# A mixture of experts behind a graph layer: gated results split into three bf16 parts and summed over tokens by bf16 products

## The chip, the core and the metric

The kernel runs on one core of a Trainium2 chip. The metric is the time of one execution on the device in microseconds (us), lower is better. A core has a TensorE (PE) for matrix products, with its weight loads shown apart (PEld), a VectorE (DVE), a ScalarE (ACT), a GpSimd (POOL), a SyncE (SP) that issues most transfers, and 16 DMA engines.

## The reference

625 nodes with 256 features go through a graph layer and then through a mixture of 64 experts, of which each node takes the best two. Only the second part is touched here:

```
logits = xf @ Wr + br
topk_logits, topk_idx = top_k(logits, 2)
gates = softmax(topk_logits, axis=1)
for e in range(64):
    h = relu(xf @ W1[e] + b1[e])          # 256 -> 512
    y = h @ W2[e] + b2[e]                 # 512 -> 256
    out = out + combine[:, e:e + 1] * y   # combine holds the gates
x = x + out
```

All of it is in fp32.

## The kernel before, in words

The graph layer, the layer norm, the router and the tables of chosen tokens come first, up to about 90 us. The tables give each expert slots for 32 tokens; a *unit* is four experts, so 128 slots. `slot_tok` holds the token of each slot and `slot_gate` its gate, one column for each unit. 16 regular units are followed by one unit (number 16) for experts that got more than 32 tokens; its weights are chosen at run time. A loop for still more such units exists and is skipped with these inputs.

In the loop over units TensorE does, for unit `c`:

- `hidden` (line 1208): 16 products of 32 x 256 x 512 into bank 1, four experts side by side.
- `combine` of unit `c - 1`, its first two tiles of tokens (line 1237).
- `hidden_T` (line 1215): four transposes of the hidden values, copied out of bank 1 by VectorE (`copy_hidden`, line 918).
- `combine` of unit `c - 1`, the other three tiles.
- `rows_T` (line 1201): transposes of the gathered rows of unit `c + 1`.
- `second_bias` (line 1220) and `result` (line 1227): the second layer into bank 3. In front of it VectorE adds the first bias (line 912) and ScalarE applies relu (line 579).

`combine` adds the results of 128 slots to the tokens they belong to. The 625 tokens are five tiles of 125; for each tile the *pick* matrix has a row for each slot and a column for each token of the tile, with the slot's gate where the token is the slot's own and zero elsewhere (`make_pick`, line 922, VectorE). The product of pick and results is added up over all units in banks 5 to 7. ScalarE copies the results out of bank 3 into `ys` (line 583). For the last regular unit, 15, the order differs: its `combine` is done as a whole ahead of `hidden` of unit 16. After the last `combine` VectorE adds the node values (line 987) and three queues store the output.

Each engine works through its own list in written order, with semaphores between them. The weights come over SyncE's queue in pairs of experts: 11 pairs of buffers for each layer. Nine are filled from the start, the others as the memory of the graph layer becomes free. A pair's first-layer buffer is loaded again once `hidden` of its unit is over (line 349), its second-layer buffer once `result` is over (line 352). Unit 16 has four loads of 512 KB for each layer (lines 382 and 385).

Of the kernel before, what the change touches and what calls it, by code (L numbers as in the profile page):

```python
# [38 lines left out]
PARTS = 3  # L39
# [23 lines left out]
def gnn_moe(nc, x, src, dst, ew, W1, b1, g1, be1, W2, b2, g2, be2, eps, Wr, br, F1, fb1, F2, fb2, out):  # L63
    ctx = ExitStack()
    with ctx:
# [6 lines left out]
        def region(name, words, tensors):  # L72
# [3 lines left out]
            def cut(*wanted):  # L76
# [85 lines left out]

        (Q,), (HIg,), (pick,) = region("windows", 2 * NODES, [
            [([EP, 2, BATCH * COLS], BF16)],
            [([NP, PARTS, TOPK * NT, ALL_UNITS], BF16)],
            [([128, 2, NT, NP], FP32)]])

# [10 lines left out]

        (e_src, e_dst, e_f, vec, brow), (Sel, slm, LO, HI, HIt), (hr, hn, iota_t) = region("edge_rows", 2361, [
            [([EROWS, EP], I32), ([EROWS, EP], I32), ([EROWS, 6, EP], FP32), ([NVEC, 128], FP32), ([1, EXPERTS], FP32)],  # L180
            [([NP, TOPK, NT, EXPERTS], FP32), ([NP, NT, EXPERTS], FP32),
             ([NP, TOPK * NT, 128], FP16), ([NP, TOPK * NT, ALL_UNITS], FP16),
             ([NP, TOPK * NT, ALL_UNITS], FP16)],
            [([128, 2, 4, 128], FP32), ([128, 2, HID], FP32), ([128, NODES + 1], FP16)]])

# [107 lines left out]
        s_g2 = sem("result_done")  # L293
        s_yc = sem("result_copied")
        s_it = sem("token_numbers_made")
        s_pk = sem("pick_matrix_ready")
# [7 lines left out]
        def total(t):  # L304

            return ps[5 + t // 2][0:NP, (t % 2) * D:(t % 2 + 1) * D]

# [107 lines left out]
        def _(pool):  # L415
# [59 lines left out]
            for c in range(MAIN):  # L475
                if c >= XG:
                    pool.wait_ge(s_xt, c - XG + 1)
                gather(c % XG, idx[:, c:c + 1])
                if SELS <= c - 2:
                    pool.wait_ge(s_g2, c - 2 - SELS + 1)  # L480
                    select(c - 2)
                if c == 1:
                    pool.wait_ge(s_gp, 1)
                    pool.iota(iota_t[:, 0:NODES].rearrange("p (t n) -> p t n", t=NT), pattern=[[1, NT], [NT, NP]], base=1, channel_multiplier=0,
                              allow_small_or_imprecise_dtypes=True).then_inc(s_it, 1)
# [18 lines left out]
        def _(act):  # L504
# [75 lines left out]

            def copy_result(c, par):
                act.wait_ge(s_g2, c + 1)
                act.activation(ys[:, par, :], ps[3][:, par * D:(par + 1) * D], ACT.Copy).then_inc(s_yc, 1)  # L583

            copy_rows(0, 0)
            for c in range(MAIN):
                if c >= 2:
                    act.wait_ge(s_g2, c - 1)
                relu(c, c % 2)
                if c + 1 < MAIN:  # L590
                    if c >= 1:
# [4 lines left out]
                copy_result(c, c % 2)  # L596

            any_over = act.value_load(oflag[0:1, 1:2], min_val=0, max_val=1)
            with act.If(any_over):
                with act.Fori(1, OVER_UNITS) as j:  # L600
                    used = act.value_load(oflag[0:1, bass.ds(j, 1)], min_val=0, max_val=1)
                    with act.If(used):
# [4 lines left out]
                        act.wait_ge(s_cb, c + 2)  # L607
                        copy_result(c, 0)
                        act.nop()
# [6 lines left out]
        def _(dve):  # L616
# [332 lines left out]
            dve.wait_ge(s_it, 1)  # L949
            for c in range(MAIN):  # L950
                copy_hidden(c, c % 2)
                if c >= 1:
# [4 lines left out]
                if c >= 2:  # L957
                    dve.wait_ge(s_cb, c - 1)
                make_pick(c % 2, slot_tok[:, c:c + 1], slot_gate[:, c:c + 1])
                if 2 <= c < 11:  # L960
                    overflow_table(c - 2)
                if c == 11:
                    dve.wait_ge(s_ovr, 1)
                    over_biases(0)
            any_over = dve.value_load(oflag[0:1, 1:2], min_val=0, max_val=1)
            with dve.If(any_over):
                with dve.Fori(1, OVER_UNITS) as j:
                    used = dve.value_load(oflag[0:1, bass.ds(j, 1)], min_val=0, max_val=1)
                    with dve.If(used):
# [6 lines left out]
                        dve.wait_ge(s_b1o, j * 2)  # L976
                        make_pick(0, over_tok[:, 0:1], over_tok[:, 1:2])
                        copy_hidden(c, 0)
                        bias_hidden(c, b1o[:, :, :])
                        dve.wait_ge(s_cb, c + 3)  # L980
                        dve.memset(over_tok[:, :], 0.0).then_inc(s_b1o, 1)
# [11 lines left out]
        def _(pe):  # L993
# [255 lines left out]
            for c in range(MAIN):  # L1249
                par = c % 2  # L1250
                if c == UNITS:
                    combine(c - 1, (c - 1) % 2)
                for pair in (2 * c, 2 * c + 1):
                    pe.wait_ge(s_w1[pair % PAIRS], loads(pair))
                pe.wait_ge(s_xtc, c + 1)
                hidden(c, par)
                if 1 <= c < UNITS:
                    combine(c - 1, (c - 1) % 2, range(2))
                hidden_T(c, par)
                if 1 <= c < UNITS:  # L1260
                    combine(c - 1, (c - 1) % 2, range(2, NT))
# [58 lines left out]
```

## Time and profile before

| what | value |
|---|---|
| three runs | 238.48 us median, 237.61 to 239.52 |
| profiled execution, its own time | 236.72 us |
| its span | 235.0 us |
| TensorE busy | 198.3 us (84%) |
| VectorE busy | 99.2 us (42%) |
| ScalarE busy | 43.0 us (18%) |
| GpSimd busy | 27.2 us (12%) |
| DMA over the span | 76.69 MB, mean 326 GB/s |
| `combine` (line 1237) | 170 instructions, 43.6 us busy |
| `make_pick` (line 922) | 17 operations, 597 ns each |
| copy of the hidden values (line 918) | 17 operations, 692 ns each |
| copy of the results (line 583) | 17 operations, 383 ns each |

The span is the time from the first to the last recorded instruction; the time of an execution is 1.72 us more. Busy shares are means over stages with different limits, so the chain of waits and the transfers have to be read stage by stage. TensorE's instructions overlap, so that the busy time of a group is more than its share of the path. An fp32 product is shown as two instructions.

### The profile page before, as it was taken

The page shows a single profiled execution, that of the slowest core. Times are in us where ns is not written, and L with a number is a line of the kernel's source. Part 1 is how long each engine was busy: PE and PEld are TensorE (multiplying, and loading weights), DVE is VectorE, ACT ScalarE, POOL GpSimd, SP SyncE. Part 2 cuts the span into 40 slices and gives each one's busy share as a digit, 9 for nine tenths or more (in the row PEclk, how much of TensorE's full clock was granted, in tenths as well). Part 3 has the DMA queues.
Part 4 walks back from the last instruction along what each step waited for, and adds up shares of the span by engine and source line. Part 5 has one row for each costly group of instructions (what it writes and reads, how often), then busy time and mean ns, then how long its engine had stood idle before and what let it go on. Part 6 is the DMA issues. An engine that isn't in the chain of part 4 may idle for free.

```text
span 235.0 us, 4295 instructions
## 1 busy us (share of the span) xinstructions
PE 198.3 (84%) x1677; PEld 131.2 (56%) x1678; DVE 99.2 (42%) x292; ACT 43.0 (18%) x96; POOL 27.2 (12%) x58
## 2 busy tenths in 40 slices
PE   4767966998779966799999999999999985949863
PEld 1656844676678953365566555665556642626342
DVE  3999944057863770332434423344123320303022
ACT  2005223022334000120221202212022102101010
POOL 5100000000000018402221022210220000000000
PEclk9999997799998898899999999999999999999999
DMA  4999999999411425799999999999999999999403
GB/s 104 298 409 406 410 409 407 409 410 408 178 48 74 172 56 199 191 370 390 418 409 411 409 409 408 414 416 418 409 409 409 406 410 410 407 418 417 186 1 112
DMA packets 21596, 76.69 MB, mean 326 GB/s; under 512 B 2341, under 2 KB 3055, under 8 KB 21574
## 3 DMA queue, kind: packets, MB, share of 16 engines
q1 hardware_dynamic: 20304, 73.26, 79.5%
q0 software_dynamic: 816, 2.23, 3.0%
q10 hardware_dynamic: 452, 0.90, 1.2%
q8 instruction: 15, 0.25, 0.4%
q14 instruction: 9, 0.06, 0.1%
HBM read 75.08 MB, written 1.30 MB: 325 GB/s over the span
## 4 chain that ended last, share of the span: by engine, by line
PE 70%; DVE 15%; issue 6%; ACT 4%; DMA 2%; SPq 0%; DVEq 0%; POOLq 0%; ACTq 0%
PE banks L1237 17%; PE banks L1227 14%; PE banks L1208 13%; PE banks L1103 6%; PE banks L1215 4%; PE banks L1220 4%; PE banks L1059 2%; PE banks L1046 2%; DVE onehot_sources L713 2%; PE banks L1201 2%; PE banks L999 2%; DMA xn_or_hT<-xf_rows,idx 2%; PE banks L1135 1%; DMA edge_rows<-in_edge_weight 1%; DVE st L792 1%
## 5 line engine op out<-in xcount | busy, mean ns | idle before, releaser
L918 DVE COPY edge_rows<-banks 128x512 f32<-128x512 f32 x17 | 11.8, 692 | 80.8 <-PE banks L1208 80.8
L1237 PE MATMUL banks<-adjacency,windows 128*125 128x256 f32 x170 | 43.6, 389 | 1.3 <-ACT adjacency L583 1.3
L1237 PEld LDWEIGHTS banks<-adjacency,windows 128*125 128x125 f32 x170 | 29.5, 188 | 17.8 <-issue 14.8
L1208 PE MATMUL banks<-w_ring,onehot_sources 128*32 128x512 f32 x224 | 31.9, 621 | 7.5 <-issue 6.9
L1227 PE MATMUL banks<-w_ring,edge_rows 128*32 128x256 f32 x448 | 30.9, 382 | 0.7 <-ACT edge_rows L579 0.7
L469 POOL DMA_INDIRECT xn_or_hT<-xf_rows,idx x17 | 18.1, 1067 | 89.9 <-PE banks L1201 54.7
L579 ACT ACTIVATE edge_rows<-nT_xw 128x512 f32<-128x512 f32 x17 | 10.7, 631 | 75.9 <-DVE nT_xw L912 75.9
L1227 PEld LDWEIGHTS banks<-w_ring,edge_rows 128*32 128x32 f32 x448 | 14.8, 109 | 12.4 <-issue 5.4
L1208 PEld LDWEIGHTS banks<-w_ring,onehot_sources 128*32 128x32 f32 x224 | 8.3, 112 | 19.2 <-issue 17.5
L912 DVE TENSOR_TENSOR nT_xw<-banks,b1T 128x512 f32<-128x512 f32 x16 | 11.1, 691 | 14.5 <-PE banks L1215 14.5
L999 PE MATMUL banks<-ident 128*128 128x128 f32 x114 | 15.8, 298 | 0.0
L1046 PE MATMUL banks<-onehot_sources 125*128 125x60 bf16 x240 | 11.4, 214 | 4.9 <-DVE onehot_sources L713 3.4
L1103 PE MATMUL banks<-adjacency,nT_xw 125*128 125x360 f32 (+1 forms) x40 | 13.7, 510 | 2.0 <-ACT adjacency L539 2.0
L999 PEld LDWEIGHTS banks<-ident 128*128 128x128 f32 x114 | 14.9, 211 | 0.1
L1046 PEld LDWEIGHTS banks<-onehot_sources 125*128 125x128 bf16 x240 | 10.5, 112 | 6.1 <-issue 6.1
L1215 PEld LDWEIGHTS banks<-ident,edge_rows 128*128 128x128 f32 x68 | 9.5, 210 | 7.2 <-DVE edge_rows L918 6.6
L1215 PE MATMUL banks<-ident,edge_rows 128*128 128x128 f32 x68 | 12.0, 300 | 1.7 <-DVE edge_rows L918 1.7
L583 ACT ACTIVATE adjacency<-banks 128x256 f32<-128x256 f32 x17 | 6.5, 383 | 36.1 <-PE banks L1227 36.1
L1103 PEld LDWEIGHTS banks<-adjacency,nT_xw 125*128 125x128 f32 x40 | 9.0, 229 | 6.3 <-issue 2.4
L461 POOL COPY adjacency<-ident 64x128 f32<-64x128 f32 x16 | 4.4, 283 | 61.8 <-PE banks L1103 45.8
L1220 PE MATMUL banks<-fb2s,adjacency 64*128 64x256 f32 x32 | 11.1, 428 | 0.0
L713 DVE TENSOR_TENSOR onehot_sources<-windows,gnn_parameters 125x480 bf16<-125x480 bf16 x30 | 10.4, 399 | 0.0
(194 smaller groups left out, 214.6 us busy)
## 6 DMA issues: line engine op xcount, KB each, us to landing
w_ring<-in_L_ffn_W SPq DMA_DIRECT2D x54, 1024.0 KB, 18.7
adjacency<-in_L_ffn_W SPq DMA_DIRECT2D x3, 1024.0 KB, 18.9
gnn_parameters<-in_L_ffn_W SPq DMA_DIRECT2D x3, 1024.0 KB, 19.0
onehot_sources<-in_L_ffn_W SPq DMA_DIRECT2D x2, 1024.0 KB, 14.6
nT_xw<-in_L_ffn_W SPq DMA_DIRECT2D x2, 1024.0 KB, 12.0
w_ring<-in_L_ffn_W SPq DMA_DIRECT2D x4, 512.0 KB, 13.9
onehot_sources<-in_L_ffn_W SPq DMA_DIRECT2D x2, 512.0 KB, 15.9
nT_xw<-in_L_ffn_W SPq DMA_DIRECT2D x2, 512.0 KB, 14.1
```

What stands on the lines that cost most here:

```text
L469: pool.indirect_dma_start(out=xg[:, s, :], out_offset=None, in_=xf_dram, in_offset=bass.IndirectOffsetOnAxis(ap=column, axis=0), bounds_ch ...
L713: ins = dve.tensor_tensor(cells(Qw[:, buf, k, :]), cells(Q[:, buf, :]), spread(eW[:, k, cols, :], COLS), ALU.mult)
L912: dve.tensor_tensor(hb[:, :, :].rearrange("p j (h n) -> p j h n", h=PER), ps[2][:, 0:512].rearrange("p (j h n) -> p j h n", j=4, h=PER), b ...
L918: dve.tensor_copy(hn[:, par, :], ps[1][:, 0:HID]).then_inc(s_hnc, 1)
L999: mm(ps[bank][:, 384:512], idt[:, :], idt[:, :], start=True, stop=True)
L1046: ins = mm(banks[:, bass.ds(place, COLS)], LO_e[:, buf, j, :], Qw[:, buf, k, j * COLS:(j + 1) * COLS], start=False, stop=False, skip_group ...
L1103: ins = mm(h_bank(0, o, c)[:, 0:b - a], xw[:, s, o * 128:(o + 1) * 128], AT[0:NP, s, a:b], start=(s == 0), stop=(s == NT - 1))
L1208: ins = mm(ps[1][rows, 0:HID], xgT[:, par, k, rows], w1e(home, h)[:, k * HID:(k + 1) * HID], start=(k == 0), stop=(k == 1))
L1215: ins = pe.transpose(ps[2][:, j * 128:(j + 1) * 128], hn[:, par, j:HID:4], idt[:, :])
L1220: mm(ps[3][:, par * D:(par + 1) * D], chosen, fb2s[:, :], start=True, stop=False, skip_group_check=True)
L1227: ins = mm(ps[3][rows, par * D:(par + 1) * D], hr[:, par, j, rows], w2e(home, h)[:, j * D:(j + 1) * D], start=False, stop=(j == 3), skip_g ...
L1237: ins = mm(total(t), pick[:, par, t, :], ys[:, par, :], start=(isinstance(c, int) and c == 0 and t % 2 == 0), stop=False, skip_group_check ...
```

## The change

`ys` is now scaled by the gate when ScalarE copies it out of bank 3 (the gate is an operand with one value for each slot). The pick matrix holds only zeros and ones, in bf16, and is 128 columns wide for each tile. VectorE splits `ys` into three bf16 parts in four operations: round to bf16, subtract, round the rest, subtract again (`split_result`). `combine` takes three bf16 products for each tile where it had one fp32 product (two instructions). `combine` of unit 15 now lies around `hidden_T` of unit 16, as for all other units.

```
--- before.py
+++ after.py
-            [([128, 2, NT, NP], FP32)]])
+            [([128, 2, NT, 128], BF16), ([128, PARTS, D], BF16)]])
...
-                    pool.iota(iota_t[:, 0:NODES].rearrange("p (t n) -> p t n", t=NT), pattern=[[1, NT], [NT, NP]], base=1, channel_multiplier=0,
+                    pool.iota(iota_t[:, :, :], pattern=[[1, NT], [NT, 128]], base=1, channel_multiplier=0,
...
-            def copy_result(c, par):
+            def copy_result(c, par, gate):
                 act.wait_ge(s_g2, c + 1)
-                act.activation(ys[:, par, :], ps[3][:, par * D:(par + 1) * D], ACT.Copy).then_inc(s_yc, 1)
+                act.activation(ys[:, par, :], ps[3][:, par * D:(par + 1) * D], ACT.Copy, scale=gate).then_inc(s_yc, 1)
...
-            def make_pick(par, token, gate):
-
-                dve.tensor_scalar(pick[:, par, :, :].rearrange("p t n -> p (t n)"),
-                                  iota_t[:, 0:NODES], token, gate,
-                                  ALU.is_equal, ALU.mult).then_inc(s_pk, 1)
+            def make_pick(par, token):
+
+                dve.tensor_scalar(pick[:, par, :, :], iota_t[:, :, :], token, None, ALU.is_equal).then_inc(s_pk, 1)
+
+            def split_result(c, par):
+
+                y = ys[:, par, :]
+                dve.wait_ge(s_yc, c + 1)
+                if c >= 1:
+                    dve.wait_ge(s_cb, c)
+                link(dve.tensor_copy(yp[:, 0, :], y))
+                link(dve.tensor_tensor(y, y, yp[:, 0, :], ALU.subtract))
+                link(dve.tensor_copy(yp[:, 1, :], y))
+                dve.tensor_tensor(yp[:, 2, :], y, yp[:, 1, :], ALU.subtract).then_inc(s_yp, 1)
...
             for c in range(MAIN):
+                if c >= 1:
+                    split_result(c - 1, (c - 1) % 2)
                 copy_hidden(c, c % 2)
...
+            split_result(MAIN - 1, (MAIN - 1) % 2)
...
                 if tiles[0] == 0:
                     pe.wait_ge(s_pk, c + 1)
-                    pe.wait_ge(s_yc, c + 1)
+                    pe.wait_ge(s_yp, c + 1)
                 for t in tiles:
-                    ins = mm(total(t), pick[:, par, t, :], ys[:, par, :], start=(isinstance(c, int) and c == 0 and t % 2 == 0),
-                             stop=False, skip_group_check=True)
+                    for k in range(PARTS):
+                        ins = mm(total(t), pick[:, par, t, :], yp[:, k, :],
+                                 start=(isinstance(c, int) and c == 0 and t % 2 == 0 and k == 0), stop=False, skip_group_check=True)
...
             for c in range(MAIN):
                 par = c % 2
-                if c == UNITS:
-                    combine(c - 1, (c - 1) % 2)
...
                 hidden(c, par)
-                if 1 <= c < UNITS:
+                if c >= 1:
                     combine(c - 1, (c - 1) % 2, range(2))
                 hidden_T(c, par)
-                if 1 <= c < UNITS:
+                if c >= 1:
                     combine(c - 1, (c - 1) % 2, range(2, NT))
```

`link` makes an operation raise a semaphore on which VectorE itself then waits.

TensorE from the last row of `result` of unit 15 to the start of `result` of unit 16, before (1237 is `combine`, 1208 `hidden`, 1215 `hidden_T`, 1220 `second_bias`, 1227 `result`; an fp32 product is one row here):

```order
L1227 MATMUL banks<-gnn_parameters,edge_rows 32x256 x2
L1227 MATMUL banks<-w_ring,edge_rows 32x256 x2
L1237 MATMUL banks<-adjacency,windows 125x256 x5
L1208 MATMUL banks<-onehot_sources 32x512 x2
L1208 MATMUL banks<-w_ring,onehot_sources 32x512 x2
L1208 MATMUL banks<-onehot_sources 32x512 x2
L1208 MATMUL banks<-w_ring,onehot_sources 32x512 x2
L1215 MATMUL banks<-ident,edge_rows 128x128 x4
L1220 MATMUL banks<-fb2s,osel 128x256
```

The same place in the changed kernel (1262 is `combine`, 1232 `hidden`, 1239 `hidden_T`, 1244 `second_bias`, 1251 `result`):

```order
L1251 MATMUL banks<-gnn_parameters,edge_rows 32x256 x2
L1251 MATMUL banks<-w_ring,edge_rows 32x256 x2
L1232 MATMUL banks<-onehot_sources 32x512 x2
L1232 MATMUL banks<-w_ring,onehot_sources 32x512 x2
L1232 MATMUL banks<-onehot_sources 32x512 x2
L1232 MATMUL banks<-w_ring,onehot_sources 32x512 x2
L1262 MATMUL banks<-windows 128x256 x6
L1239 MATMUL banks<-ident,edge_rows 128x128 x4
L1262 MATMUL banks<-windows 128x256 x9
L1244 MATMUL banks<-fb2s,osel 128x256
```

The five products of `combine` that stood ahead of `hidden` of unit 16 have become six behind it and nine behind the transposes.

VectorE at the end of unit 15 and in unit 16, before (918 copies the hidden values, 912 adds the bias, 922 makes the pick matrix):

```order
L918 COPY edge_rows<-banks 128x512
L912 TENSOR_TENSOR nT_xw<-banks,b1T 128x512
L922 TENSOR_SCALAR windows<-edge_rows,slot_tok,slot_gate 128x625
L918 COPY edge_rows<-banks 128x512
L912 TENSOR_TENSOR nT_xw<-banks,b1o 128x512
L922 TENSOR_SCALAR windows<-edge_rows,slot_tok,slot_gate 128x625
```

The same in the changed kernel (922 copies the hidden values, 916 adds the bias, 926 makes the pick matrix, 934 to 937 split the results):

```order
L926 TENSOR_SCALAR windows<-edge_rows,slot_tok 128x640
L934 CAST windows<-adjacency 128x256
L935 TENSOR_TENSOR adjacency<-adjacency,windows 128x256
L936 CAST windows<-adjacency 128x256
L937 TENSOR_TENSOR windows<-adjacency,windows 128x256
L922 COPY edge_rows<-banks 128x512
L916 TENSOR_TENSOR nT_xw<-banks,b1o 128x512
L926 TENSOR_SCALAR windows<-edge_rows,slot_tok 128x640
L934 CAST windows<-adjacency 128x256
L935 TENSOR_TENSOR adjacency<-adjacency,windows 128x256
L936 CAST windows<-adjacency 128x256
L937 TENSOR_TENSOR windows<-adjacency,windows 128x256
```

The four operations of a unit's split stand in front of the copy of the next unit's hidden values, and those of unit 16 at the very end.

## Rows read from the trace of the kernel before

**Rows 1.** The page: its first line and the GB/s of 40 equal slices.

```profile
span 235.0 us, 4295 instructions
...
GB/s 104 298 409 406 410 409 407 409 410 408 178 48 74 172 56 199 191 370 390 418 409 411 409 409 408 414 416 418 409 409 409 406 410 410 407 418 417 186 1 112
```

**Rows 2.** The chain of waits, one unit in the middle: start us, us, what.

```profile
144.41 1.72 PE banks L1208 x16
146.13 1.06 PE banks L1237 x4
...
147.76 1.29 PE banks L1237 x6
...
151.77 0.41 PE banks L1208
```

**Rows 3.** The chain of waits, the pauses before `hidden` of units 13 to 15.

```profile
188.45 1.16 issue
...
197.10 2.75 issue
...
207.34 3.02 issue
```

**Rows 4.** SyncE's queue: a load's issue; issues of a line, and issue to landing.

```profile
191.35 2.36 SPq L349 DMA_DIRECT2D adjacency<-in_L_ffn_W  x1
...
DMA to landing us min/median/max: 6.8/18.7/20.0
...
L382 SPq DMA_DIRECT2D w_ring<-in_L_ffn_W x2: 375/444/512, 201.7 to 202.8; - x2
...
DMA to landing us min/median/max: 13.0/15.0/16.9
```

**Rows 5.** Busy time by stretch: PE, PEld, DVE, ACT, POOL, PEclk, DMA share, GB/s.

```profile
93.00:94.00 1.00, 1.00 (x8) 0.27 (x4) 0.00 (x0) 0.00 (x0) 0.70 (x2) 0.50 0.28 78
...
208.00:209.00 1.00, 0.00 (x0) 0.00 (x0) 0.00 (x0) 0.00 (x0) 0.00 (x0) 1.00 1.02 418
...
222.00:223.00 1.00, 0.75 (x8) 0.00 (x0) 0.18 (x1) 0.00 (x0) 0.00 (x0) 1.00 0.02 8
```

**Rows 6.** The chain of waits, from `result` of unit 15 to the end.

```profile
215.98 1.91 PE banks L1227 x32
...
218.50 2.39 PE banks L1237 x10
220.90 1.90 PE banks L1208 x16
...
223.57 0.76 PE banks L1215 x4
...
226.01 1.97 PE banks L1227 x32
...
228.59 1.98 PE banks L1237 x8
```

**Rows 7.** Groups of VectorE and ScalarE, shapes apart: busy us, mean ns, idle before.

```profile
L862 DVE TENSOR_TENSOR nT_xw<-edge_rows 125x640 f32<-125x640 f32 x1 | 0.8, 824 | 0.0
L690 DVE TENSOR_TENSOR gnn_parameters<-gnn_parameters 125x160 bf16<-125x160 f32 x1 | 0.3, 326 | 0.0
L689 DVE CAST gnn_parameters<-gnn_parameters 125x160 bf16<-125x160 f32 x1 | 0.2, 243 | 0.0
...
L583 ACT ACTIVATE adjacency<-banks 128x256 f32<-128x256 f32 x17 | 6.5, 383 | 36.1 <-PE banks L1227 36.1
L516 ACT ACTIVATE nrm<-mv,bn_eps 125x5 f32<-125x5 f32 x1 | 0.3, 299 | 12.7 <-DVE mv L734 12.7
L566 ACT ACTIVATE gt<-gt 125x5 f32<-125x5 f32 x1 | 0.2, 208 | 1.5 <-DVE gt L831 1.5
```

**Rows 8.** TensorE in order of time: 16-bit products, and the first `hidden`.

```profile
87.60 0.53 PE L1193 MATMUL banks<-windows,edge_rows 125*128 125x78 bf16 x10 [0.47 <-DVE windows L899]
...
91.92 3.36 PE L1208 MATMUL banks<-w_ring,onehot_sources 128*32 128x512 f32 x16 [0.56 <-ACT onehot_sources L574]
```

More of the change, by code:

```diff
@@ L160, in gnn_moe @@
             [([128, 2, 2 * HID], FP32), ([128, 2, 2, 128], FP32)]])
-        (Q,), (HIg,), (pick,) = region("windows", 2 * NODES, [
+        (Q,), (HIg,), (pick, yp) = region("windows", 2 * NODES, [
             [([EP, 2, BATCH * COLS], BF16)],
             [([NP, PARTS, TOPK * NT, ALL_UNITS], BF16)],
-            [([128, 2, NT, NP], FP32)]])
+            [([128, 2, NT, 128], BF16), ([128, PARTS, D], BF16)]])
         (identE, zero), (ocmp,) = region("windows_and_nodes", 384, [
@@ L177, in gnn_moe @@
             [([128, 2, 4 * D], FP32)]])
-        (e_src, e_dst, e_f, vec, brow), (Sel, slm, LO, HI, HIt), (hr, hn, iota_t) = region("edge_rows", 2361, [
+        (e_src, e_dst, e_f, vec, brow), (Sel, slm, LO, HI, HIt), (hr, hn, iota_t) = region("edge_rows", 2368, [
             [([EROWS, EP], I32), ([EROWS, EP], I32), ([EROWS, 6, EP], FP32), ([NVEC, 128], FP32), ([1, EXPERTS], FP32)],
@@ L183, in gnn_moe @@
              ([NP, TOPK * NT, ALL_UNITS], FP16)],
-            [([128, 2, 4, 128], FP32), ([128, 2, HID], FP32), ([128, NODES + 1], FP16)]])
+            [([128, 2, 4, 128], FP32), ([128, 2, HID], FP32), ([128, NT, 128], FP16)]])
         (xnp,), (hT,), (xg,) = region("xn_or_hT", NT * D, [
@@ L294, in gnn_moe @@
         s_yc = sem("result_copied")
+        s_yp = sem("result_parts_ready")
+        s_rs = sem("overflow_result_step")
         s_it = sem("token_numbers_made")
@@ L304, in total @@
         def total(t):
-            return ps[5 + t // 2][0:NP, (t % 2) * D:(t % 2 + 1) * D]
+            return ps[5 + t // 2][:, (t % 2) * D:(t % 2 + 1) * D]
         def adjacency_rows(b, first, count):
@@ L595, in _ @@
                     act.wait_ge(s_cb, c - 1)
-                copy_result(c, c % 2)
+                if c == 0:
+                    act.wait_ge(s_gxc, 1)
+                copy_result(c, c % 2, slot_gate[:, c:c + 1])
             any_over = act.value_load(oflag[0:1, 1:2], min_val=0, max_val=1)
@@ L607, in _ @@
                         act.wait_ge(s_cb, c + 2)
-                        copy_result(c, 0)
+                        copy_result(c, 0, over_tok[:, 1:2])
                         act.nop()
@@ L958, in _ @@
                     dve.wait_ge(s_cb, c - 1)
-                make_pick(c % 2, slot_tok[:, c:c + 1], slot_gate[:, c:c + 1])
+                make_pick(c % 2, slot_tok[:, c:c + 1])
                 if 2 <= c < 11:
@@ L976, in _ @@
                         dve.wait_ge(s_b1o, j * 2)
-                        make_pick(0, over_tok[:, 0:1], over_tok[:, 1:2])
+                        make_pick(0, over_tok[:, 0:1])
                         copy_hidden(c, 0)
                         bias_hidden(c, b1o[:, :, :])
+                        dve.wait_ge(s_yc, c + 1)
+                        dve.tensor_copy(yp[:, 0, :], ys[:, 0, :]).then_inc(s_rs, 1)
+                        dve.wait_ge(s_rs, j * 3 - 2)
+                        dve.tensor_tensor(ys[:, 0, :], ys[:, 0, :], yp[:, 0, :], ALU.subtract).then_inc(s_rs, 1)
+                        dve.wait_ge(s_rs, j * 3 - 1)
+                        dve.tensor_copy(yp[:, 1, :], ys[:, 0, :]).then_inc(s_rs, 1)
+                        dve.wait_ge(s_rs, j * 3)
+                        dve.tensor_tensor(yp[:, 2, :], ys[:, 0, :], yp[:, 1, :], ALU.subtract).then_inc(s_yp, 1)
                         dve.wait_ge(s_cb, c + 3)
```

## The prediction, made before the changed kernel was run

> **What bounds the kernel now.** I read the page first, then the chain of waits through the expert loop, then the transfers beside its waits, and last the costliest groups for prices.
>
> The page's slices show that from about 106 us to 217 us the core's DMA engines move about 410 GB/s without a pause [rows 1]. That is the stream of expert weights. One unit (four experts) has 4.2 MB of it, so about 10.2 us at that rate. TensorE needs only 7.36 us for a unit: in the chain, one `hidden` starts at 144.41 and the next at 151.77, with no idle time between [rows 2]. TensorE therefore lives on the stock loaded before the loop, and eats it up. The chain shows it waiting in front of `hidden` for 1.16, 2.75 and 3.02 us before units 13, 14 and 15, under "issue", which is how a wait for a transfer looks [rows 3]. Two rows tell that it is the stream. In one of the idle microseconds the DMA share is full at 418 GB/s while no engine computes [rows 5]. And the last regular first-layer load was issued at 191.35; with the 18.7 us from issue to landing that is usual for it, it lands at 210.05 [rows 4], and `hidden` of unit 15 starts at 207.34 + 3.02 = 210.36.
>
> So the time is the start of `hidden` of unit 15, **fixed by the stream at 210.36**, and a tail behind it that is a chain over TensorE, VectorE and ScalarE. Everything that TensorE saves before that point only lengthens the three waits, which are 6.93 us together. The stream is started by the releases of units 0 and 1, ahead of the first `result` that is split, and from 106 us on the slices show no pause that an earlier release could fill.
>
> **The change, part by part.**
>
> *The products of `combine`.* Before, five fp32 products per unit are ten instructions, 1.06 + 1.29 = 2.35 us, so 0.235 each [rows 2]. Now there are fifteen bf16 ones of 256 columns. No row has that shape. From below, an fp32 instruction goes over its 256 columns twice, so half of it is 0.118. From the other side, ten 16-bit products of 78 columns, each with its own load of weights 128 columns wide, take 0.53 us [rows 8]. Less about 0.2 us for the drain of the last that is 0.037 each, and scaled by columns 0.121. Clean streaming at 2.4 GHz would be 0.107. I take 0.110, so 1.65 us a unit, with 0.107 to 0.121 as close bounds and 0.235 (as fp32) as the far one. That saves 0.70 us a unit, and at the unit level it is hidden by the waits.
>
> *The split.* VectorE gets four operations per unit, each waiting for the one before. An fp32 cast to bf16 of 160 elements took 243 ns, a two-input operation 326 ns for 160 elements and 824 for 640 [rows 7]. The last two give 1.04 ns an element over a fixed 160; the cast then costs 0.52 an element. For 256 elements that is 293 and 426 ns, so 2 x 293 + 2 x 426 = 1.44 us, and with three hand-overs of about 0.03, 1.53 us. The bounds are 1.23 (all at the rows for 160) and 1.80 (all at the slow form). In the loop it lies beside `hidden`, which is 1.72 us. A part of it sticks out, as follows.
>
> The Trainium skill, page "VectorE: DVE Perf Modes", the section on the TRN2 errata, gives 58 cycles plus the elements over the mode's factor; worked out from it, the split would be an estimated 1.16 us, the gain 2.3 us and the time 236.2. The trace disagrees: the same formula makes 144 ns of the cast that took 243 [rows 7], and the measurement decides.
>
> *ScalarE's copy with the gate as a scale.* The copy is 383 ns today. The new form reads a scale of one value per partition. ScalarE with such a bias took 299 ns for five elements, without 208 [rows 7], so I take +0.09, 0.47 in all; the bounds are nothing and twice that.
>
> *A unit in the loop.* Let R be the end of a `result`. The copy ends at R + 0.10 + 0.47, the split at R + 2.13, and the products can start at R + 2.27, since it takes 0.14 until the first starts. `hidden` ends at R + 1.75, so TensorE now idles 0.5 us in every unit where it had none. The copy of the hidden values queues on VectorE behind the split and is ready at R + 2.85, while the first six products end at R + 2.93: just covered. The unit becomes 7.36 - 2.35 + 1.65 + 0.5, about 7.15 us, against 10.2 for the stream. So the loop ends where it did. The moved iota (640 values instead of 625) and the matrix of zeros and ones (one operand fewer, half the bytes) run where nobody waits, and cost nothing; if they did not, the 0.2 us by which the unit got shorter would pay for them.
>
> *The tail.* Unit 15 starts at 210.36 and ended at 215.98 + 1.91 = 217.89 [rows 6]. Its first products took 1.06; the new ones take 0.66, but the copy of the hidden values (0.69) is now what the transposes wait for, so 0.28 is saved there. The others save 1.29 - 0.99 = 0.30. The unit ends at 217.31. Now comes **the large term**. Before, TensorE waited for the copy and did ten products, from 218.50 to 220.89, ahead of `hidden` of unit 16 at 220.90 [rows 6]. Now that `hidden` goes first, as soon as its weights are there. The last of its four loads is issued at 202.8 and takes 13.0 to 16.9 us, 15.0 in the middle [rows 4], so it lands about 217.8 and not much before TensorE is free. I start `hidden` at 217.85, and it ends at 219.75. The split of unit 15 is over at 217.31 + 2.13 = 219.44, so it hides here. The hidden values are copied by 220.5, behind the first six products. From the transposes to `result` it took 226.01 - 223.57 = 2.44 us before [rows 6], most of it idle on TensorE; the nine products, 0.99, fit in. `result` of unit 16 thus starts at 222.96 instead of 226.01. The stream's last bytes come between 222 and 223 [rows 5], so the weights are there just in time. It ends at 224.93 instead of 227.98: **3.05 us gained**.
>
> Then it pays back. From there to the first product it was 228.59 - 227.98 = 0.61 us. Now it is 0.08 + 0.47 + 0.03 + 1.53 + 0.14 = 2.25: **1.64 lost**. The products up to the fourth tile were 1.98 us for eight, that is seven steps of 0.235 and 0.33 for the last; now eleven steps of 0.110 and 0.28 make 1.49: **0.49 gained**. What follows (addition, store, 235.0 - 230.57 = 4.43 us) stays.
>
> The sum is 3.05 - 1.64 + 0.49 = 1.90 us. The span becomes 233.1 and the profiled execution 236.72 - 1.90 = 234.8. That execution was 1.76 us below the median of the three runs, so for the median I say 238.48 - 1.90 = **236.6 us**. With the bounds of the split, the copy, the products and half a microsecond either way on the landings, this case runs from 235.9 to 237.6.
>
> **The rivals.** Against a median of 238.48, one per cent is 2.4 us, about what a measurement of this kernel can tell from no change.
>
> *The loads of weights are not hidden (slower).* If each bf16 product costs as much as an fp32 instruction, 0.235, a unit takes 9.04 us and TensorE no longer has time to spare. It decides from the point where a unit passes 7.36 + 6.93 / 15 = 7.82 us, which is 0.154 us a product. At 0.235, `hidden` of unit 15 starts at 203.43 + 15 x 1.68 = 228.6, and with 2 to 3 us of dearer products in the tail the time is about 258. Against it stands the 0.037 us for a load of 128 columns with its product [rows 8]. The Trainium skill, page "TensorE: Matmul & The Clock Gate", section on LDWEIGHTS, gives columns over 1.2 GHz, 107 ns for 128; added to every product, an estimate by that rule is 0.214 us each and about 253 us. Chance 0.04.
>
> *The clock falls (same to slightly slower).* At 93 to 94 us the granted clock was 0.50, and the first `hidden` took 3.36 us [rows 5, 8] against 1.90 at full clock; TensorE had idled on both sides of two short transposes before. Today it keeps full clock over the waits of 3.02 us. The change adds 0.5 us of idle to each unit and makes the pause before the last products 2.25 us instead of 0.61. If the clock falls there, eleven steps at 0.21 cost 1.2 us more; if it falls before unit 15 as well, 1.5 more. Both make 239.3. Chance 0.14, of it 0.03 over 1% slower with more such drops.
>
> *TensorE is the bound after all (faster).* If the three waits are not the stream, the loop shrinks by 15 x 0.2 and the time is about 233.6. Full DMA share and the matching landing speak against it. Chance 0.07.
>
> *The stream ends elsewhere.* Its last landing sets both `hidden` and `result` of unit 16. A microsecond earlier with a cheap split gives 235.6, a microsecond later 237.6. Chance 0.13, half of it faster by over 1%.
>
> *The forecast* has 0.62. The point of 236.1 lies 0.5 us below it, so 0.18 of that is faster by over 1%, 0.43 within, 0.01 above.
>
> **How the numbers follow.** Faster: 0.18 + 0.07 + 0.06 = 0.31. Slower: 0.04 + 0.03 + 0.01 = 0.08. Within 1%: 0.61. The range goes from 235.3 (landings early, split cheap) to 239.3 (both drops of the clock); it leaves out the two cases where something else bounds the loop.
>
> **What would show it.** Right: DMA at about 410 GB/s to about 217 us; `hidden` of unit 15 near 210.4; longer waits ahead of units 13 to 15; `hidden` of unit 16 directly behind or within 1 us of `result` of unit 15; a chain at the end with ScalarE 0.47, four VectorE operations of 0.29 and 0.43, and 1.5 us of products. Wrong: a start of unit 15 moved by over 1 us, a unit in the middle above 7.8 us, or a granted clock below 1.0 behind unit 13.

## The result, and the profile of the changed kernel

Over 19 executions of each, the median went from 238.73 us (236.76 to 240.09) to **236.64 us** (234.16 to 238.57). The ratio is 0.988, with a 95% interval of 0.985 to 0.991. Ratios and intervals are of means and leave out executions that lie over 1.5% above the fastest of their kernel, here 7 of the 19 of the changed kernel and none of before; by the medians of all of them the ratio is 0.991.

The page of the changed kernel:

```profile
span 233.8 us, 4542 instructions
...
PE 189.9 (81%) x1762; PEld 125.5 (54%) x1763; DVE 118.9 (51%) x360; ACT 42.9 (18%) x96; POOL 27.2 (12%) x58
...
GB/s 94 288 408 405 411 407 408 410 408 411 217 0 112 182 11 230 184 342 413 390 410 410 408 408 409 415 416 418 411 411 409 407 408 409 409 413 414 289 4 110
...
L1262 PE MATMUL banks<-windows 128*128 128x256 bf16 x255 | 33.2, 272 | 10.1 <-DVE windows L937 10.0
...
L934 DVE CAST windows<-adjacency 128x256 bf16<-128x256 f32 x17 | 5.0, 294 | 46.4 <-ACT adjacency L585 46.4
...
L585 ACT ACTIVATE adjacency<-banks,slot_gate 128x256 f32<-128x256 f32 x17 | 8.1, 474 | 34.8 <-PE banks L1251 34.8
```

TensorE is 8 us less busy and VectorE 20 us more, and the stream of weights is as it was: 410 GB/s up to about 217 us, as in [rows 1]. The new row on L1262 names what the products now wait for: the last operation of the split (L937), 10.0 us over all units.

The chain of waits of the changed kernel, from the pause ahead of unit 14 to the end (start us, us, what; L1232 is `hidden`, L1262 `combine`, L1239 the transposes, L1251 `result`):

```profile
196.85 3.56 issue
...
207.59 2.99 issue
210.59 1.92 PE banks L1232 x16
212.51 0.76 PE banks L1262 x6
...
213.31 0.75 PE banks L1239 x4
214.06 0.98 PE banks L1262 x9
...
215.91 1.86 PE banks L1251 x32
217.78 0.29 issue
218.07 1.93 PE banks L1232 x16
...
223.24 1.97 PE banks L1251 x32
...
225.29 0.48 ACT adjacency L585
...
225.80 0.30 DVE windows L934
...
226.13 0.43 DVE adjacency L935
...
226.58 0.30 DVE windows L936
...
226.91 0.44 DVE windows L937
...
227.48 0.83 PE banks L1262 x6
...
228.34 1.34 DVE w_ring L1011 x2
```

Set beside [rows 3] and [rows 6], three things are to be seen. `hidden` of unit 15 starts at 210.59 instead of 210.36, so nothing that became cheaper in the loop has moved it. `hidden` of unit 16 starts 0.29 us behind `result` of unit 15, where before ten products and a copy lay between, 3.0 us. And between the last `result` and the last `combine` there are now five operations of ScalarE and VectorE in a row, 2.27 us instead of 0.61.

So the profile alone suggests that the gain is the order and that the arithmetic costs. That is what the experiments had to tell apart.

Two measures are used throughout, because the profiled executions differ by up to 4 us in when the loop begins. **The tail** is the span less the start of `hidden` of unit 15: 235.0 - 210.36 = 24.6 us before and 233.8 - 210.59 = 23.2 with the change. **The work of the tail** is its part up to the end of the third of VectorE's final additions, behind which only stores are left. These are the additions, before and with the change:

```profile
230.59 1.02 DVE L987 TENSOR_TENSOR w_ring<-xs,banks 125x512 f32<-125x512 f32 x2 [0.18 <-PE banks L1237]
```

```profile
228.34 1.67 DVE L1011 TENSOR_TENSOR w_ring<-xs,banks 125x512 f32<-125x512 f32 x3 [1.00 <-PE banks L1262]
```

So the work was 230.59 + 1.02 - 210.36 = 21.25 us before and 228.34 + 1.67 - 210.59 = 19.42 with the change. The rest, behind the third addition, lies between 3.3 and 3.95 us in the profiles of this study, so a difference of up to 0.6 us between two tails can be the landing of the stores alone.

### The profile page after: what moved, and what is told of

Read it like the earlier page. It is cut to its first block, busy times and chain, and to the rows that moved or that the text cites. A ratio compares the mean times of both kernels' runs of the same rounds, so it can differ in the third digit from the quotient of the medians.

```text
span 233.8 us, 4542 instructions
## 1 busy us (share of the span) xinstructions
PE 189.9 (81%) x1762; PEld 125.5 (54%) x1763; DVE 118.9 (51%) x360; ACT 42.9 (18%) x96; POOL 27.2 (12%) x58
## 4 chain that ended last, share of the span: by engine, by line
PE 58%; DVE 23%; issue 8%; ACT 6%; DMA 2%; SPq 0%; DVEq 0%; ACTq 0%; POOLq 0%
PE banks L1251 14%; PE banks L1262 13%; PE banks L1127 6%; PE banks L1232 5%; PE banks L1244 4%; PE banks L1239 4%; ACT adjacency L585 3%; PE banks L1083 3%; DVE adjacency L935 2%; DVE windows L937 2%; PE banks L1070 2%; PE banks L1225 2%; DVE windows L934 2%; DVE windows L936 2%; DVE onehot_sources L717 2%
## 5 line engine op out<-in xcount | busy, mean ns | idle before, releaser
L1262 PE MATMUL banks<-windows 128*128 128x256 bf16 x255 | 33.2, 272 | 10.1 <-DVE windows L937 10.0
L1262 PEld LDWEIGHTS banks<-windows 128*128 128x128 bf16 x255 | 23.9, 98 | 26.8 <-issue 24.5
L1232 PE MATMUL banks<-w_ring,onehot_sources 128*32 128x512 f32 x224 | 31.8, 619 | 7.6 <-issue 7.0
L1251 PE MATMUL banks<-w_ring,edge_rows 128*32 128x256 f32 x448 | 30.9, 382 | 0.7 <-ACT edge_rows L581 0.7
L934 DVE CAST windows<-adjacency 128x256 bf16<-128x256 f32 x17 | 5.0, 294 | 46.4 <-ACT adjacency L585 46.4
L1251 PEld LDWEIGHTS banks<-w_ring,edge_rows 128*32 128x32 f32 x448 | 14.8, 109 | 12.4 <-issue 5.3
L1232 PEld LDWEIGHTS banks<-w_ring,onehot_sources 128*32 128x32 f32 x224 | 8.3, 112 | 19.2 <-issue 17.5
L1023 PE MATMUL banks<-ident 128*128 128x128 f32 x114 | 16.7, 309 | 0.0
L1023 PEld LDWEIGHTS banks<-ident 128*128 128x128 f32 x114 | 15.8, 221 | 0.1
L585 ACT ACTIVATE adjacency<-banks,slot_gate 128x256 f32<-128x256 f32 x17 | 8.1, 474 | 34.8 <-PE banks L1251 34.8
L1239 PE MATMUL banks<-ident,edge_rows 128*128 128x128 f32 x68 | 11.5, 291 | 1.0 <-DVE edge_rows L922 0.9
L1239 PEld LDWEIGHTS banks<-ident,edge_rows 128*128 128x128 f32 x68 | 9.5, 208 | 3.9 <-DVE edge_rows L922 3.7
```

What stands on the lines that cost most here:

```text
L1023: mm(ps[bank][:, 384:512], idt[:, :], idt[:, :], start=True, stop=True)
L1232: ins = mm(ps[1][rows, 0:HID], xgT[:, par, k, rows], w1e(home, h)[:, k * HID:(k + 1) * HID], start=(k == 0), stop=(k == 1))
L1239: ins = pe.transpose(ps[2][:, j * 128:(j + 1) * 128], hn[:, par, j:HID:4], idt[:, :])
L1251: ins = mm(ps[3][rows, par * D:(par + 1) * D], hr[:, par, j, rows], w2e(home, h)[:, j * D:(j + 1) * D], start=False, stop=(j == 3), skip_g ...
L1262: ins = mm(total(t), pick[:, par, t, :], yp[:, k, :], start=(isinstance(c, int) and c == 0 and t % 2 == 0 and k == 0), stop=False, skip_gr ...
```

## The experiments

### The changed kernel again

No edit. The experiments were timed in three sets, each with its own executions of the kernel before, and in two of them the changed kernel ran again beside the others.

> The changed kernel once more, as the yardstick for the others of this call. Expected as in its first profile: ratio to before 0.988 (0.985 to 0.992), last unit's `hidden` within 0.6 us behind `result` of unit 15, span some 1.2 to 2.5 us below that of before.

Measured: median 237.12 us (7 executions) against 239.10, ratio 0.988 (0.982 to 0.993). Its tail is 235.4 - 211.91 = 23.5 us. `hidden` of unit 16 came 0.73 us behind `result` of unit 15, a little more than expected. This profile shows what the first one did not: TensorE's clock. Stretches of unit 14, of the pause for the last split and of the last products (start and end; length, PE, PEld, DVE, ACT, POOL; granted clock, DMA share, GB/s):

```profile
202.00:203.00 1.00, 1.00 (x13) 0.31 (x8) 0.00 (x0) 0.00 (x0) 0.00 (x0) 1.00 1.04 414
203.00:204.00 1.00, 1.00 (x8) 0.00 (x0) 0.00 (x0) 0.00 (x0) 0.00 (x0) 0.52 1.03 410
204.00:205.00 1.00, 1.00 (x8) 0.73 (x6) 0.69 (x1) 0.00 (x0) 0.00 (x0) 0.50 1.03 410
...
228.00:229.00 1.00, 0.00 (x0) 0.00 (x0) 0.93 (x3) 0.00 (x0) 0.00 (x0) 1.00 0.00 0
...
230.50:231.00 0.50, 0.50 (x5) 0.33 (x3) 0.30 (x1) 0.00 (x0) 0.00 (x0) 0.50 0.00 0
```

Behind a pause of 2.55 us the clock fell from 2.4 to 1.2 GHz in unit 14, and it fell once more in the last products, behind the pause for the split. The first fall made `hidden` 2.38 us instead of 1.92 and the next six products 1.39 instead of 0.76. It cost nothing in the end, since unit 15 waited another 1.76 us for its weights. The second delayed the second of the final additions by 0.3 us (231.01 instead of 230.11 + 0.63, the step between the additions in the first profile). The work of this tail is 20.16 us, 0.7 more than in the first profile: 0.4 from the later `hidden` of unit 16 and 0.3 from the clock. In the span most of that is hidden again, because the rest behind the additions was short this time (3.3 us instead of 3.8).

### Only the order changed

```
# the kernel before, all in fp32
-                if c == UNITS:
-                    combine(c - 1, (c - 1) % 2)
...
-                if 1 <= c < UNITS:
+                if c >= 1:
                     combine(c - 1, (c - 1) % 2, range(2))
```

and the same for the other three tiles.

> The kernel before, with nothing changed but the place of `combine` of unit 15 (around the transposes of unit 16 instead of ahead of its `hidden`), all in fp32. Theory A (the gain is the order, the split costs in the tail): `result` of unit 15 ends as before at about 217.9, `hidden` of unit 16 starts right behind it instead of at 220.9, `result` of unit 16 starts at about 223.3 instead of 226.0, and the last ten instructions follow 0.6 us behind it: 2.7 us gained on the kernel before, ratio 0.9885, and 0.8 us less than the changed kernel. Theory B (the gain comes from the cheaper bf16 products in the loop): at most 0.5 us gained, ratio 0.998 or more.

Measured: 234.75 us (11 executions) against 239.10, ratio 0.987 (0.983 to 0.991). The chain of this kernel from `hidden` of unit 15 on (L1208 `hidden`, L1237 `combine`, L1227 `result`):

```profile
210.80 1.93 PE banks L1208 x16
...
216.43 1.86 PE banks L1227 x32
218.29 1.92 PE banks L1208 x16
220.22 1.06 PE banks L1237 x4
...
223.69 1.91 PE banks L1227 x32
...
226.21 1.98 PE banks L1237 x8
```

`hidden` of unit 16 follows `result` of unit 15 without a gap, and the tail is 232.7 - 210.80 = 21.9 us: 2.7 less than before, as expected, and 1.3 less than in the changed kernel. Its work is 18.43 us, 2.8 less than before and 1.0 less than in the changed kernel. Theory B falls: without a single bf16 product of the results the kernel gains at least as much as with them. By the ratios of this set the two are equal (0.987 and 0.988, the latter from four executions); by the medians and by the chain the order alone is ahead.

It was run twice more.

> The kernel with only the order changed, a second time, on whatever chip this call gets, since the first call put it at 234.75 us beside 239.1 for before. Theory A: 2.7 us below before, ratio 0.9885, and 0.8 us (0.3%) below the changed kernel. If the split makes the executions more prone to a fall of TensorE's clock as well, more than 0.8 us below the changed kernel.

Measured: 234.1 us (6 executions) against 238.43, ratio 0.981 (0.976 to 0.986); tail 232.3 - 210.43 = 21.9, work 18.43.

> Only the order changed, all in fp32, beside the changed kernel on the same chip. Two profiles put its way from `hidden` of unit 15 to the end at 21.9 us, against 24.6 before and 23.2 to 23.5 with the change. Theory A: 1.3 to 1.6 us below the changed kernel and 2.7 below before, ratio 0.985 to 0.989. If the falls of the clock in the long last pause of the changed kernel cost on top, 2 us or more below it.

Measured: 235.56 us (6 executions) against 238.47, ratio 0.980 (0.970 to 0.990); tail 232.9 - 210.91 = 22.0, work 18.49. The changed kernel in the same set:

> The changed kernel a third time, as the yardstick on this call's chip: median 236 to 237, ratio 0.985 to 0.992, times in an upper and a lower group 2 to 3 us apart.

Measured: 236.28 us (6 executions), ratio 0.989 (0.981 to 0.997), tail 233.3 - 210.01 = 23.3, work 19.47.

All executions of the four sets (the first result and the three of the experiments) taken together have medians of 238.73 us for before (80 executions), 236.70 for the change (32) and 234.69 for the order alone (23); their means are 238.65, 236.81 and 235.03, each of the last two with a standard error of 0.3. The order alone beats the changed kernel by 1.8 us, give or take 0.4 by these errors. Part of that lies in the executions that the intervals leave out, 12 of 32 against 3 of 23: with the others alone, 20 of each, the means are 235.75 and 234.69, a difference of 1.1 us, give or take 0.3. The profiles show 1.2 to 1.6 us in the tail and 1.0 (in one profile 1.7) in its work.

### The parts without the order

```
# the changed kernel
+                if c == UNITS:
+                    combine(c - 1, (c - 1) % 2)
...
-                if c >= 1:
+                if 1 <= c < UNITS:
...
```

> The changed kernel with `combine` of unit 15 put back as a whole ahead of `hidden` of unit 16, as it was before. Theory A: the products wait for the split, from the end of `result` of unit 15 it is 2.2 us until the first one and 1.65 us of products, so `hidden` of unit 16 starts at about 221.2; then the last split and products as in the changed kernel: 1.5 us slower than before, ratio 1.006. Theory B: the bf16 products keep their gain whatever the order: ratio 0.990.

Measured: 240.38 us (11 executions) against 239.10, ratio 1.0065 (1.0025 to 1.0104): slower than before, at the expected size. With the old order the split of unit 15 is on the path too:

```profile
217.21 1.91 PE banks L1251 x32
...
219.20 0.48 ACT adjacency L585
...
221.39 1.80 PE banks L1262 x15
223.19 1.90 PE banks L1232 x16
```

From the end of `result` (219.12) to `hidden` of unit 16 it is 4.07 us, against 3.01 before (217.89 to 220.90 in [rows 6]). Its tail of 27.2 us is 1.1 us longer than the 1.5 us expected on top of 24.6. `hidden` of unit 16 starts 11.31 us behind that of unit 15 instead of 10.8, which is 0.5 of it. From the first of the last products to the end of the third addition it takes 2.70 us instead of 2.53 (here too the granted clock fell to 0.50), 0.2. The rest behind the additions is 0.5 us longer than before, and 0.03 is in the last pause.

### What the last split costs

The splits of units 0 to 15 stay; of the last one only the first cast is left, so two of the three parts of the last unit's results are those of the unit before.

```
-            split_result(MAIN - 1, (MAIN - 1) % 2)
+            dve.wait_ge(s_yc, MAIN)
+            dve.wait_ge(s_cb, MAIN - 1)
+            dve.tensor_copy(yp[:, 0, :], ys[:, (MAIN - 1) % 2, :]).then_inc(s_yp, 1)
```

> The changed kernel with the last split cut to its first operation (one cast; the second and third part of the last unit's results are those of the unit before). All other splits stay. Theory A: only the last split is on the path, and its three other operations with their hand-overs are 0.43 + 0.29 + 0.43 + 0.09 = 1.24 us: the last `combine` starts about 1.0 us behind the end of the last `result` instead of 2.3, and the time is 1.2 us below the changed kernel, ratio to before 0.983. Rival (other splits are on the path too): less than half of the split's cost is in the last one, and the time falls by 0.5 us or less.

Measured: the last pause is 1.03 us (227.40 to 228.43) instead of 2.27, exactly the 1.24 us of three operations:

```profile
225.44 1.97 PE banks L1253 x32
...
228.43 0.83 PE banks L1264 x6
```

The tail is 234.9 - 212.71 = 22.2 instead of 23.2 to 23.5, its work 18.24 instead of 19.42. The times don't show it (the changed kernel did not run in this set): 236.51 us (6 executions), ratio 0.988 (0.983 to 0.994). With a profile whose loop began 2.8 us later than that of the first profile of the changed kernel, and six executions, a gain of 1.2 us is not confirmed by the times; it rests on the chain.

The cleaner form keeps the output whole: the last unit's results are not split, and its `combine` is five fp32 products with a pick matrix of zeros and ones in fp32, which is made in a weight buffer that is free by then.

```
# in combine
-                    pe.wait_ge(s_yp, c + 1)
+                    if last:
+                        pe.wait_ge(s_yc, c + 1)
+                    else:
+                        pe.wait_ge(s_yp, c + (1 if isinstance(c, int) else 0))
...
-                    for k in range(PARTS):
-                        ins = mm(total(t), pick[:, par, t, :], yp[:, k, :],
+                    for k in range(1 if last else PARTS):
+                        ins = mm(total(t), pick32[:, t, :] if last else pick[:, par, t, :], ys[:, par, :] if last else yp[:, k, :],
```

> The changed kernel, except that the last unit's results are not split: its pick matrix of zeros and ones is made in fp32 (in a weight buffer that is free by then) and the last `combine` is five fp32 products. Theory A: the bf16 products of the loop are worth nothing and the last split is what costs, so this lies at the kernel with only the order changed: 0.7 us from the end of the last `result` to the first product instead of 2.3, ten instructions of 0.235, 1.0 to 1.4 us below the changed kernel, ratio 0.984. Rival (the split hurts in the loop too): closer to the changed kernel than to the other.

Measured: 234.15 us (6 executions, four of them between 233.67 and 234.18, two at 238.3 and 238.5), ratio 0.981 (0.973 to 0.989), tail 232.4 - 210.18 = 22.2, work 18.36, which is 1.1 below the changed kernel of the same set in both. Its end:

```profile
222.85 1.97 PE banks L1255 x32
...
224.90 0.48 ACT adjacency L585
...
225.52 1.98 PE banks L1270 x8
```

0.70 us from `result` to the products. It cannot be told from the kernel with only the order changed (22.2 against 22.0 in the tail, 18.4 against 18.4 to 18.5 in the work). So fifteen bf16 products in place of five fp32 ones in 16 units are worth nothing here, and the last split was what cost.

### Is the stream the bound of the loop?

> The changed kernel with 14 of the 15 bf16 products of `combine` left out for the results of units 0 to 12 (the split and the semaphores stay; those units' results are missing in the output, all but a fifteenth of the work). Stream theory: 13 x 14 x 0.11 = 20 us of TensorE's work less, but `hidden` of unit 15 stays at 210.4 to 212 and the time stays that of the changed kernel, ratio to before 0.988. Rival (TensorE is the bound of the loop): units shorter by up to 1 us, time 5 us or more below, ratio 0.97.

```
-                for t in tiles:
-                    for k in range(PARTS):
+                for t in (tiles if not isinstance(c, int) or c > 12 else (4,) if tiles[-1] == 4 else ()):
+                    for k in range(PARTS if not isinstance(c, int) or c > 12 else 1):
...
```

Measured: 237.60 us (10 executions), ratio 0.992 (0.986 to 0.998), `hidden` of unit 15 at 212.49, later than expected (212) and not earlier. So 182 products fewer gain nothing. But the experiment tells less than it was meant to. Two units of it on TensorE, in order of time (start us, us, what):

```profile
146.30 1.93 PE L1232 MATMUL banks<-w_ring,onehot_sources 128*32 128x512 f32 x16
...
153.59 1.93 PE L1232 MATMUL banks<-w_ring,onehot_sources 128*32 128x512 f32 x16
```

A unit still takes 7.29 us: with the products gone, `result`, the copy of the results, the split, the copy of the hidden values, the transposes, the bias and relu form a chain of the same length. The rival, shorter units, was never put to the test. The opposite experiment does test the slack, each product being issued twice for units 0 to 12:

```
-                    for k in range(PARTS):
+                    for k in (range(PARTS) if not isinstance(c, int) or c > 12 else (0, 1, 2, 0, 1, 2)):
```

> The changed kernel with each of the 15 products issued twice for the results of units 0 to 12 (their sum counts double in the output). A unit grows by 15 x 0.109 = 1.64 us to about 9.0. The pauses for weights at units 13 to 15 were 7.0 us together in the profile of the changed kernel; 13 x 1.64 = 21.3 us are added. Stream theory with that slack: `hidden` of unit 15 about 14 us later, time about 251 us, ratio 1.05. If TensorE had no slack: 21 us later, 258 us. If the stream hid it all: no change.

Measured: 253.78 us (2 executions), ratio 1.063 (1.055 to 1.071), between the 251 and the 258 of the two theories. The trace settles it. In this profile `result` of unit 0 ran at half clock, and `hidden` of unit 15 started at 228.93:

```profile
101.21 3.65 PE banks L1251 x32
```

```profile
228.93 0.60 PE L1232 MATMUL banks<-w_ring,onehot_sources 128*32 128x512 f32 x2
```

`result` of unit 0 ended at 104.86, against 98.92 + 1.97 = 100.89 in the changed kernel, 4.0 us later. With the slack of 7.03 us (the pauses 0.48, 3.56 and 2.99 of the changed kernel) `hidden` of unit 15 should start at 210.59 - 7.03 + 4.0 + 21.3 = 228.9; without any slack it would be 235.9. A unit took 8.98 us, as expected. So of 25.3 us more on TensorE ahead of unit 15, 7.0 cost nothing and the other 18.3 moved it by 18.3.

### Does TensorE's clock matter in the tail?

Products of the identity fill the pauses. They go into a part of bank 1 whose values have been copied out by then and that the next `hidden` overwrites:

```
+                if 14 <= c < UNITS:
+                    keep_warm(1, 18)
...
+            keep_warm(1, 15)
             combine(MAIN - 1, (MAIN - 1) % 2, last=True)
```

> The changed kernel with TensorE kept busy by products of the identity into an unused part of bank 1: 18 of them ahead of the weights' waits of units 14 and 15, 15 of them in the pause ahead of the last `combine`. They leave the results alone. If some executions of the changed kernel lose their clock in these pauses (its times lie in two groups, 234.2 to 236.6 and 237.1 to 238.6), the upper group should go: median 1 to 1.5 us below that of the changed kernel. If the spread comes from elsewhere (the start, the graph layer), the same median within 0.5 us and the same spread.

Measured: 239.29 us (12 executions), ratio 1.005 (1.001 to 1.010). This was mis-sized. 18 of these fp32 products are 36 instructions and took 4.2 us, more than the pauses:

```profile
209.33 4.22 PE banks L1023 x36
213.55 1.90 PE banks L1232 x16
```

They pushed `hidden` of unit 15 to 213.55, and the last ones pushed the last `combine` 1.3 us further. It says nothing on the clock, but shows from the other side that a delay of unit 15 is paid for. With 7 in each place:

> As the first trial with added products of the identity, but with 7 in each place instead of 18 and 15: that trial showed 0.117 us for each of the two instructions of one, so that 18 took 4.2 us and outlasted the pauses. Seven take 1.64 us and end inside the pauses of 3.0 and of 2.27 us. Clock theory (a pause of 2.2 to 3 us lets the clock fall in some executions, and in the tail that is paid for): median 0.5 to 1.5 us below that of the changed kernel, and no granted clock under 1.0 behind unit 13 in the profile. Rival (the spread is made ahead of the loop, and the tail's share is nothing): same median within 0.4 us.

Measured: 236.13 us (12 executions), ratio 0.992 (0.987 to 0.996), against 236.28 for the changed kernel in the same set. The median is the same. The tail (236.0 - 213.09 = 22.9 us) is 0.3 below, but its work is 19.49 us against 19.42 and 19.47 in the changed kernel, so that is the landing of the stores. In the profiled execution the clock stays at 1.0 through all of these stretches, and still eight executions lie at 234.8 to 236.5 and four at 237.7 to 238.5. So falls of the clock in the tail, though they happen, are not what spreads the times. In the profiles of this study the start of the first `hidden` lies at 91.4 to 92.6 in those that put `hidden` of unit 15 at 210.0 to 210.9, and at 94.4 to 95.3 in those that put it at 211.9 to 213.1. Three profiles stand outside: those with the doubled and with the 18 filler products, which moved unit 15 themselves, and the kernel with one product, where the loop began at 91.3 and unit 15 came at 212.49, for a reason that is not known. In the others what moves it is ahead of the loop; the pages differ there in the granted clock (this one, with the loop late, against the first of the changed kernel):

```profile
PEclk9999996899995699799999999999999999999998
```

```profile
PEclk9999997699889799799999999999999999999999
```

How the clock in the graph layer makes these 3 us was not tried.

## Why the prediction came out right

**The forecast** was 236.6 us for the median, by a gain of 1.9; measured were 236.64 and 2.1. By its steps:

- *The stream fixes unit 15 at 210.36.* 210.59 in the profile, 210.01 in a later one. The slack of about 7 us was shown by the doubled products. When the loop itself starts 3 us late, unit 15 moves as well, by 1 to 3 us, which the prediction did not say.
- *A bf16 product costs 0.110.* Nine took 0.98, so 0.109 each. But when the six in front had to wait for the split they took 0.81 instead of 0.66.
- *The split costs 1.53 us, the cast 293 ns and the two-input operation 426.* 294 and 426 ns, and 1.55 us from the first start to the last end. The prediction's estimate from the formula in the Trainium skill, page "VectorE: DVE Perf Modes", section on the TRN2 errata (58 cycles plus the elements over the mode's factor), was 1.16 us for the split (its terms add up to 1.13) and is 0.4 us too low here.
- *The scale costs ScalarE 0.09 us.* 474 instead of 383 ns.
- *A unit becomes 7.15 us.* It was 7.3 to 7.4, as long as before: the split holds the products back by 2.33 us from the end of `result`, and the six that follow are slower. The idle time was foreseen, its size (0.6 instead of 0.5 us) was a little too small, and the waits for weights hid it, as the forecast had it.
- *3.05 us gained up to the end of `result` of unit 16.* From the start of unit 15 it took 17.62 us before (227.98 - 210.36) and 14.62 now (225.21 - 210.59): 3.00. `hidden` of unit 16 did wait for its weights, for 0.29 us.
- *1.64 us lost to the last split.* 2.27 instead of 0.61: 1.66.
- *0.49 us gained by the last products.* From the first of them to the end of the third addition it took 3.02 us before (231.61 - 228.59) and 2.53 now (230.01 - 227.48): 0.49. VectorE's three additions now follow each other without a pause, 0.63 us a step, so they set the pace and no longer the products; that it comes to the same 0.49 is a near tie.
- *What follows (addition, store) stays.* **This is the term that was off.** Behind the third addition it took 3.4 us before (235.0 - 231.61) and 3.8 now (233.8 - 230.01), because SyncE waited 2.6 us instead of 2.1 for the last store to land:

```profile
SPq L65 <- DMA out<-w_ring: 2.6, 1, 2.6
```

That is no doing of the change. The kernel with seven filler products has the same additions in a row and waits 1.5 us, and the one with the last products in fp32 has them apart as before and waits 2.7:

```profile
SPq L65 <- DMA out<-w_ring: 1.5, 1, 1.5
```

```profile
SPq L65 <- DMA out<-w_ring: 2.7, 1, 2.7
```

Over all profiles it is 1.5 to 2.7 us. What makes the last store land sooner or later is not shown.

The terms as measured, 3.00 - 1.66 + 0.49 - 0.40 = 1.43, are the 1.4 us by which the profile's tail shrank, instead of 1.9. The median shrank by 2.1 and the mean of all executions by 1.8, give or take 0.3, so the exact match of the median is partly luck.

**The rivals.** Loads of weights that are not hidden: excluded by 0.109 us a product. The clock: falls behind pauses of 2.5 to 3.0 us were seen, also in the kernel with only the order changed (`hidden` of unit 14 in 3.07 us), but there the next wait for weights swallows them. In the last products the price was 0.3 us and not 1.2: the granted clock was still full while the first six ran and fell only behind them, in the two profiles that show a fall there. TensorE as the bound of the loop: excluded by the doubled products. A stream that ends elsewhere: with the start of the loop unit 15 moved by up to 3 us between profiles of the changed kernel and its variants. The kernel before has one profile only, so that it moves alike there is assumed, not shown.

What the prediction had in its sum but did not draw out is the main finding: of its three terms, +3.05, -1.64 and +0.49, the first comes nearly whole from moving `combine` of unit 15 and needs no bf16 at all. With fp32 the same move gives 2.8 us of the 3.0 (17.62 less 225.60 - 210.80 = 14.80), and pays nothing back.

## What to carry to other kernels

When an engine runs ahead of a stream of transfers, cheaper work on it buys nothing until the last transfer has landed; read the chain from there to the end, and cost each operation of a change separately for the loop and for that tail. A split that swaps one expensive product for several cheap ones moves work to another engine, and where that engine's result is awaited, as behind the last unit, it is latency and not throughput that counts. If a change bundles an order with an arithmetic, time each alone: here, by the medians of all executions, the order gives 1.7%, the arithmetic alone costs 0.5%, and both together give 0.9%.

## What the runs showed of the hardware that was not expected

- The granted clock fell to half behind pauses of only 2.55 us (unit 14, changed kernel) and 2.75 us (order alone, two profiles), but stayed full over 2.75 and 3.18 us in the third profile of that same kernel and over 3.02, 3.56 and 2.99 us in others; `hidden` then takes up to 3.35 us instead of 1.92.
- One of ScalarE's operations with a scale of one value per partition took 474 ns against 383 without, for the same 128 x 256 elements.
- VectorE's pick matrix of 128 x 640 in bf16 without a gate took 378 ns, against 597 for 128 x 625 in fp32 with one; nobody waited for either.
- SyncE's last wait, for the same six stores of the output to land, took anything from 1.5 to 2.7 us. It does not follow how far apart the additions in front of the stores lie: 1.5, 1.7, 1.8, 2.6 and 2.7 us with three additions in a row, 1.9, 2.0, 2.1 and 2.7 us with a pause between them.
